# A transformer block on one core: the output projection of a batch among the attention units of the next

## The chip, the cores and the metric

One core of a Trainium2 chip runs the whole program. The metric is device time in microseconds, from one launch to its end. The kernel before takes 2309.95 us (median of 3 runs, 2309.15 to 2313.4).

## What is computed

One block of a conditioned transformer, all in float32, B = 8 batches of T = 512 tokens with D = 576 features, H = 16 heads of 36, hidden width 4 x 576 = 2304:

```python
mods = (silu(c) @ ada_w + ada_b)[:, None, :]
m0, m1, m2, m3, m4, m5 = jnp.split(mods, 6, axis=-1)
y = layer_norm(x) * (1.0 + m1) + m0
x = x + m2 * attention(y, qkv_w, qkv_b, out_w, out_b)   # softmax(q k^T / 6) v @ out_w + out_b
y = layer_norm(x) * (1.0 + m4) + m3
y = gelu(y @ w1 + b1, approximate=True)
x = x + m5 * (y @ w2 + b2)
```

## The kernel before

The precision of float32 comes from splitting. Every operand of a product is rounded to fp32r (the "hi" part, made on ACT) and the rest is kept as a second fp32r number (the "lo" part, made by DVE as value minus hi). A product is then three matmuls per 128 rows of the contraction: hi x hi, hi x lo, lo x hi. The last 64 of the 576 features fill a tile of 128 partitions twice, once for hi and once for lo weights, so the fifth contraction step needs two matmuls.

The program has a prologue (modulation vectors, attention weights split, first batch projected), then **stage A**, the attention of batch 0 to 7, then **stage B**, the MLP of batch 0 to 7. Each engine has its own instruction stream; semaphores with running counts tie them together. In stage A a loop `Fori(0, B - 1)` runs `body(b, True)` for batches 0 to 6 and `body(B - 1, False)` is the last.

**A batch of stage A is 32 units**, two for each head; a unit treats 256 of the 512 keys. In a unit PE makes two transposed score products `sct` (L1378), ACT takes exp of them (L786, `e_f`) and rounds (L797, `e_hi`), DVE makes `e_lo` (L1045; in odd units POOL makes half of it, L638), and in the next unit PE multiplies with `v_sb` into `pv` (`product`, four matmuls, L1330). After a head's two units ACT copies `pv` out (`head_out`, L751), PE transposes it back (`merge_head`, L1340), DVE takes the reciprocal of the denominator and sums hi and lo columns (`norm`, L991, L992), and POOL multiplies them into `attn` (`normalise_head`, L625, L630).

The exponent needs the row maxima before. For each group of four heads (a quarter q of the batch) sixteen score tiles (`scores`, L1244) are computed once more in the other orientation and reduced by DVE (`max_of`, L906); table `SCORE_TILES` puts 2 or 3 of them in each of the first six units of the quarter before. `maxima` (job M, L1253) turns them into four rows with -1 on the diagonal (`nident`); ACT rounds (L795), DVE makes the low part (`neg_low`, L912), and SP copies both rows into the stack `qs` (`load_neg`, L405), where they are two extra contraction rows.

**Jobs.** The other PE work of stage A is written as jobs in a table by unit (`unit_jobs`): `P c` projects a chunk of 128 features of q and k (14 matmuls of 512 columns, L1197), `V half t` projects v for 128 tokens (14 of 288 columns, L1226 to L1229), `T k` transposes 128 features of the normalised input (L1236), `M q` the maxima, `Y t half` the output projection (L1447 to L1450). They alternate over two PSUM banks `mm`; `bank_free` waits until the job two places back has been taken out. For P, ACT makes the high part (`chunk_hi`, L695) and DVE the low part (`chunk_low`, L892) into `dense`, SP writes both to DRAM (`write_chunk`, L380) and reads them back as stacks `qs` and `ks` for four heads (`load_stack`, L397, in two halves of two heads, six DMAs each). A half stack may be loaded when the units that used the stack before it have issued their `sct`.

After unit 31 comes the **flush**, with no attention unit beside it: chunk 7 of the next batch, the last product, heads 14 and 15, V(1,0), then, once POOL has finished all heads, `transpose_attn` (L1431, into banks of `scs` and `pv`), V(1,1), and eight Y jobs. ACT and DVE make `at_hi` and `at_lo` (L826, L1085); DVE multiplies each result by m2 (`times_m2`, L1097) and POOL adds it to `xt` (L663), which holds x + m2 * bias (made by POOL in units 20 to 27, L655); SP stores that to `x1` (L548).

The input of batch b+1 is loaded into `xt` at the start of batch b, its layer norm runs on DVE in units 3 to 7 (L868 to L881), with a copy of the last 64 features behind the 576 so that five transposes of 128 cover all, and T runs in units 8 to 11. After T the tile `xt` is loaded a second time with x for the residual.

In the last batch ACT and DVE also split the MLP's weights in pieces of 128 x 2304 (`piece_high` L771, `piece_low` L1000): each is loaded into one buffer `raw_b`, and SP waits for both parts of a piece before it loads the next (L418).

**Stage B** runs per batch 18 times `up` (14 matmuls, L1197) and `down` (24 matmuls, L1496, L1499) and five transposes of the next input (`transpose_b`, L1355).

Of the kernel before, what the change touches and what calls it, by code (L numbers as in the profile page):

```python
# [27 lines left out]
P = 128  # L28
EPS = 1e-6
# [3 lines left out]
DP = NK * P  # L33
# [13 lines left out]
RAW = E  # L47
# [3 lines left out]
def v_count(uses, half, t):  # L51


    place = half * NT + t
    if uses.jobs is PROLOGUE:
        return place
    return uses.b * 2 * NT + place + (0 if place >= NT + 2 else 2 * NT)


def p_batch(uses, c):  # L60

    if uses.jobs is PROLOGUE:
        return 0
    return uses.b if c == NC - 1 else uses.b + 1
# [27 lines left out]
def unit_jobs(has_next):  # L92

    jobs = {unit: [] for unit in range(UN)}
    jobs[1], jobs[2], jobs[4] = [("P", NC - 1)], [("V", 1, 2)], [("V", 1, 3)]
    if has_next:
        for k, unit in enumerate((8, 8, 9, 10, 11)):
            jobs[unit].append(("T", k))  # L100
    for q in range(NQ if has_next else NQ - 1):
        jobs[8 * q + 6].append(("M", (q + 1) % NQ))
    if has_next:
        for c, unit in enumerate((13, 15, 19, 21, 25, 27, 31)):
            jobs[unit].append(("P", c))
        for t, unit in enumerate((17, 22, 23, 29)):
            jobs[unit].append(("V", 0, t))

    jobs["flush"] = [("P", 7), ("V", 1, 0), ("V", 1, 1)] if has_next else []
    for t in range(NT):  # L110
        jobs["flush"] += [("Y", t, 0), ("Y", t, 1)]
    return jobs


def in_order(jobs):
    return [j for k in list(range(UN)) + ["flush"] for j in jobs[k]]


V_FIRST = [(0, t) for t in range(NT)] + [(1, 0), (1, 1)]
PROLOGUE = ([("T", k) for k in range(NK)] + [("P", c) for c in range(NC - 2)]  # L120
            + [("V",) + v for v in V_FIRST] + [("M", 0), ("P", NC - 2)])
JOBS = {True: unit_jobs(True), False: unit_jobs(False)}
N_BODY = len(in_order(JOBS[True]))
assert N_BODY % 2 == 0 and len(PROLOGUE) % 2 == 0


SCORE_TILES = {0: (0, 1), 1: (2, 3, 4), 2: (5, 6, 7), 3: (8, 9, 10), 4: (11, 12, 13), 5: (14, 15)}
N_SCORE = HQ * NT
SCORES_WITH_V = 3
PIECE_UNITS = (7, 15, 22, 25, 28)  # L130
PIECE_CHUNKS = (1, 5, 9, 13)


class Uses:


    def __init__(self, first, jobs, b=0):
        self.first, self.jobs, self.b = first, jobs, b
# [5 lines left out]
    def before(self, job):  # L144

        earlier = [j for j in self.jobs[:self.jobs.index(job)] if self.bank(j) == self.bank(job)]
        return earlier[-1] if earlier else None
# [6 lines left out]
def body_uses(b, has_next):  # L154
    return Uses(b * N_BODY + len(PROLOGUE), in_order(JOBS[has_next]), b)


def conditioned_block(nc, x, cond_t, wqk, bqk, wv, bv, wo, bo, w1, b1, w2, b2, ada_w, ada_b, out):
# [19 lines left out]
    small_at = lay.at  # L178
    nident = lay.tile("nident", [P, P])
    bqk_sb = lay.tile("bqk_sb", [P, NC])  # L180
    rowmax = lay.tile("rowmax", [P, NT, H])
    rden = lay.tile("rden", [P, 4, NT, 1])
    negmax = lay.tile("negmax", [HQ, 2, T], F32R)
    small_end = weights_at = lay.at
# [4 lines left out]
    y_hi = lay.tile("y_hi", [P, NK, T], F32R)  # L189
    y_lo = lay.tile("y_lo", [P, NK, T], F32R)  # L190
    y_tmp = lay.tile("y_tmp", [P, 2, T])
    dense = lay.tile("dense", [P, 2, 2, T], F32R)

    v_at = lay.at
    v_sb = lay.tile("v_sb", [P, NT, H, VW], F32R)
    v_end = lay.at
    wo_hi = lay.tile("wo_hi", [P, NK, D], F32R)
    wo_lo = lay.tile("wo_lo", [P, NK - 1, D], F32R)
    attn = lay.tile("attn", [P, NT, DP])
    xt = lay.tile("xt", [P, NT, DP])  # L200
# [67 lines left out]
    def w2_part(j, part):

        m, i = divmod(j, 4)  # L270
        return w2_pieces[m][:, i, part, :] if m < len(w2_pieces) else w2_last[2 * i + part][:, :]
# [9 lines left out]
    def at_psum(t, part):  # L281
# [27 lines left out]
    scaled = sem("scaled")  # L309
# [15 lines left out]
    neg_hi = sem("neg_hi")  # L325
# [15 lines left out]
    at_done = sem("at_done")  # L341
    yb_done = sem("yb_done")
    r_add = sem("r_add")
    x1_out = sem("x1_out")
    sp_steps = sem("sp_steps")
# [3 lines left out]
        "raw w_hi w_lo mm_full xn_in xr_in modt_in m5_in chain var_done rstd_done c5_done"  # L349
        " scaled xhat_done ztmp_done zhi_done z_done g_done hhi_done h_done m2_done yo_done"  # L350
# [25 lines left out]
    def _(sp):  # L376
# [24 lines left out]
        def load_neg(count, q):  # L401

            sp.wait_ge(neg_done, count)
            for n in range(2):
                sp.dma_start(f32(qs[q % 2][3 * HD + n:3 * HD + n + 1, :, :]), f32(negmax[:, n, :])  # L405
                             ).then_inc(rows_in[q % 2], 16)

        def load_x(b, done):
            for t in range(NT):
                sp.dma_start(xt[:, t, 0:D], x[b, t * P:(t + 1) * P, :]).then_inc(done, 16)  # L410


        def load_piece(n):


            if n > 0:
                sp.wait_ge(sems_b["w_hi"], n)
                sp.wait_ge(sems_b["w_lo"], n)  # L418
            raw_in = sems_b["raw"]
            if n < 4:  # L420
                sp.dma_start(raw_b[:, :], w1[n * P:(n + 1) * P, :]).then_inc(raw_in, 16)
            elif n == 4:
                sp.dma_start(raw_b[0:TAIL, :], w1[4 * P:D, :]).then_inc(raw_in, 16)
                sp.dma_start(raw_b[TAIL:P, :], w1[4 * P:D, :]).then_inc(raw_in, 16)
            else:
                j = 4 * (n - 5)
                m = min(4, NJ - j)
                sp.dma_start(raw_b[:, 0:m * D].rearrange("p (j n) -> p j n", n=D),
                             w2[j * P:(j + m) * P, :].rearrange("(j p) n -> p j n", p=P)).then_inc(raw_in, 16)

        def load_x1(b):
            for t in range(NT):
                sp.dma_start(xn[:, t, 0:D], x1[b, t * P:(t + 1) * P, :]).then_inc(sems_b["xn_in"], 16)
# [5 lines left out]
        sp.sem_inc(x1_out, 16)  # L439
# [39 lines left out]
        sp.wait_ge(s_const, 7)  # L479
# [4 lines left out]
        sp.wait_ge(s_const, 8)  # L484
# [7 lines left out]
        def body(b, has_next):  # L492
            if has_next:
                sp.wait_ge(x1_out, b * 64 + 16)
                load_x(b + 1, xn_in)
                sp.wait_ge(y_done, b * NK + NK)
                gather_mod(sp, 0, b + 1, modt_in)
            write_chunk(b, NC - 1)
            if not has_next:

                for i in range(2):
                    sp.wait_ge(dense_out[i], slot_writes(b, NC - 1 - i) + 16)
                load_piece(0)

            load_stack(b, 2, 0, b * UN)
            load_neg(b * NQ + 2, 1)
            load_stack(b, 2, 1, b * UN)
            if has_next:

                sp.wait_ge(mm_full, body_uses(b, has_next).full(("T", NK - 1)))  # L510
            sp.wait_ge(x1_out, b * 64 + 16)
            load_x(b, xr_in)
            sp.dma_start(m2_sb[:, :], mods[2, b].partition_broadcast(P)).then_inc(m2_in, 16)
            sp.dma_start(c2_sb[:, :], bias_o.partition_broadcast(P)).then_inc(m2_in, 16)
            if not has_next:
                load_piece(1)
            load_stack(b, 3, 0, b * UN + 8)
            if has_next:
                write_chunk(b + 1, 0)
            load_neg(b * NQ + 3, 2)  # L520
            if has_next:
                write_chunk(b + 1, 1)
            load_stack(b, 3, 1, b * UN + 8)
            if has_next:
# [3 lines left out]
            else:  # L528
                load_piece(2)
            load_neg(b * NQ + 4, 3)  # L530
            if has_next:
# [4 lines left out]
                load_neg(b * NQ + 5, 0)  # L536
                write_chunk(b + 1, 6)
                load_stack(b + 1, 1, 1, b * UN + 24)
                write_chunk(b + 1, 7)
            else:  # L540
                load_piece(3)
                sp.wait_ge(sct_full, b * UN + 24 + 1)
                load_x1(0)
                for n in range(4, 7):
# [1015 lines left out]
```

## Time and profile before

| | us |
|---|---|
| median of 3 runs | 2309.95 |
| the profiled execution | 2307.99 |
| its span, first to last instruction | 2306.2 |
| prologue, up to the first unit | 131.26 |
| batches 0 to 6 of stage A | 151.25 to 152.54 each |
| batch 7 of stage A | 151.65 |
| stage B | 960.51 |
| PE busy over the span | 2120.8 (92%) |
| mean granted clock | 0.969 of 2.4 GHz |

The engines are PE (TensorE), PEld (its weight loads), DVE (VectorE), ACT (ScalarE), POOL (GpSimd) and SP (SyncE, which here issues every DMA). A matmul's busy time is longer than its place in the stream, since matmuls overlap: the distance between starts is what one costs. Granted clock 1.00 is 2.4 GHz, 0.50 is 1.2 GHz. A wait is put down to the instruction that released it.

### The profile page before, as it was taken

Reading aid. Unit: us, or ns where it says so; the run is one execution under the profiler, and the core shown is the slowest. Engines: PE = TensorE matmul, PEld = TensorE weight load, DVE = VectorE, ACT = ScalarE, POOL = GpSimd, SP = SyncE. Lnnn points to the kernel's source line nnn. Section 1 sums busy time; section 2 is a strip of 40 time slices with the busy share of each in tenths; the row PEclk is TensorE's granted clock in tenths of the full one; section 3 lists DMA queues with packets and bytes.
Section 4 is the critical chain, followed back from the end, with each engine's and each line's share of the span. In section 5 each row is a group of like instructions: output and inputs, shape, how many; then the busy total and the mean of one; then the engine's idle time right before and its main releaser. Section 6 shows DMA issues by size and latency. Waiting matters only on the chain.

```text
span 2306.2 us, 34637 instructions
## 1 busy us (share of the span) xinstructions
PE 2120.8 (92%) x11708; PEld 1745.8 (76%) x11708; DVE 1164.7 (51%) x1996; ACT 1032.4 (45%) x1338; POOL 463.3 (20%) x429
## 2 busy tenths in 40 slices
PE   5879989889899898998997699999999999999998
PEld 2457757767677577775784389898989898989897
DVE  3377588586775876858758723222222222222211
ACT  2157477475674764756747722323222322222321
POOL 0013324223232242332422500110101010101010
PEclk8999999999999999999999699999999999999999
DMA  8424233333243333323334221202020201011000
GB/s 262 144 71 130 89 116 107 100 108 105 82 137 106 104 102 98 120 95 101 113 111 128 83 83 54 81 1 72 0 72 0 72 0 59 12 32 39 21 32 21
DMA packets 117891, 188.19 MB, mean 82 GB/s; under 512 B 33402, under 2 KB 33402, under 8 KB 117164
## 3 DMA queue, kind: packets, MB, share of 16 engines
q1 hardware_dynamic: 117812, 187.30, 26.1%
q8 instruction: 30, 0.49, 0.1%
q14 instruction: 49, 0.40, 0.1%
HBM read 129.99 MB, written 56.74 MB: 81 GB/s over the span
## 4 chain that ended last, share of the span: by engine, by line
PE 46%; DVE 4%; ACT 2%; issue 1%; DMA 0%; POOL 0%; DVEq 0%; SPq 0%; POOLq 0%; ACTq 0%
PE mm L1197 20%; PE pv L1496 9%; PE scs L1499 6%; PE sct L1499 6%; PE pv L1330 1%; PE mm L1447 1%; DVE rowmax L906 1%; DVE e_lo L1045 1%; PE scs L1244 1%; PE sct L1378 1%; PE mm L1226 1%; PE mm L1355 1%; ACT w_hi L771 0%; DVE xr L1135 0%; DVE c_sb L1132 0%
## 5 line engine op out<-in xcount | busy, mean ns | idle before, releaser
L1121 DVE TENSOR_TENSOR h_lo<-g_f,h_hi 128x512 fp32r<-128x512 f32 x144 | 104.6, 726 | 683.2 <-ACT h_hi L846 683.2
L843 ACT ACTIVATE g_f<-mm,b_sb 128x512 f32<-128x512 f32 x144 | 99.2, 689 | 674.3 <-PE mm L1197 674.3
L906 DVE TENSOR_REDUCE rowmax<-scs 128x1 f32<-128x512 f32 x512 | 338.6, 682 | 89.9 <-PE scs L1244 89.8
L786 ACT ACTIVATE e_f<-sct 128x1024 f32<-128x1024 f32 x256 | 260.5, 1017 | 175.0 <-PE sct L1378 175.0
L638 POOL TENSOR_TENSOR e_lo<-e_f,e_hi 128x512 fp32r<-128x512 f32 x128 | 184.9, 1444 | 665.0 <-ACT e_hi L797 665.0
L1045 DVE TENSOR_TENSOR e_lo<-e_f,e_hi 128x1024 fp32r<-128x1024 f32 (+1 forms) x256 | 287.5, 1123 | 57.9 <-ACT e_hi L797 57.4
L1197 PE MATMUL mm<-z_hi,w_hi 128*128 128x512 f32 x720 | 283.0, 393 | 7.1 <-DVE z_lo L1024 6.5
L1197 PE MATMUL mm<-z_lo,w_hi 128*128 128x512 f32 x720 | 281.8, 391 | 0.0
L1496 PE MATMUL pv<-w_piece,h_hi 128*128 128x256 f32 x1024 | 280.6, 281 | 1.3 <-DVE h_lo L1121 1.3
L1244 PE MATMUL scs<-ks,qs 108*128 108x512 f32 x512 | 211.5, 438 | 68.6 <-DVE rowmax L906 68.6
L797 ACT ACTIVATE e_hi<-e_f 128x1024 fp32r<-128x1024 f32 x256 | 270.8, 1058 | 7.1
L1197 PE MATMUL mm<-z_hi,w_lo 128*128 128x512 f32 x576 | 224.2, 389 | 0.0
L1496 PEld LDWEIGHTS pv<-w_piece,h_hi 128*128 128x128 f32 x1024 | 195.5, 191 | 8.7 <-issue 2.1
L1378 PE MATMUL sct<-qs,ks 110*128 110x512 f32 x512 | 168.7, 411 | 13.8 <-DMA qs<-negmax 8.1
L1330 PE MATMUL pv<-e_lo,v_sb 128*74 128x512 f32 x512 | 168.3, 411 | 14.1 <-DVE e_lo L1045 13.6
L1244 PEld LDWEIGHTS scs<-ks,qs 108*128 108x128 f32 x512 | 98.8, 195 | 107.3 <-DVE rowmax L906 93.6
L1330 PE MATMUL pv<-e_hi,v_sb 128*74 128x512 f32 x512 | 168.6, 412 | 2.2 <-DVE o_sum L992 2.2
L1197 PEld LDWEIGHTS mm<-z_hi,w_hi 128*128 128x128 f32 x720 | 135.7, 188 | 34.7 <-DVE z_lo L1024 9.5
L1197 PEld LDWEIGHTS mm<-z_lo,w_hi 128*128 128x128 f32 x720 | 135.2, 188 | 22.9
L1499 PE MATMUL scs<-w_piece,h_hi 128*128 128x320 f32 x512 | 148.1, 312 | 0.0
L1499 PE MATMUL sct<-w_piece,h_hi 128*128 128x320 f32 x512 | 148.0, 312 | 0.0
L592 POOL TENSOR_TENSOR rstd<-moments,eps_half 128x4 f32<-128x4 f32 x16 | 3.2, 202 | 715.9 <-DVE moments L872 715.9
(145 smaller groups left out, 4319.2 us busy)
## 6 DMA issues: line engine op xcount, KB each, us to landing
qk_scr<-dense SPq DMA_DIRECT2D x72, 512.0 KB, 3.1
qs<-qk_scr SPq DMA_DIRECT2D x192, 144.0 KB
ks<-qk_scr SPq DMA_DIRECT2D x192, 144.0 KB
xt<-in_x SPq DMA_DIRECT2D x64, 288.0 KB, 3.7
x<-xt SPq DMA_DIRECT2D x32, 288.0 KB, 2.1
raw_b<-in_w SPq DMA_DIRECT2D x8, 1152.0 KB, 5.3
xn<-x SPq DMA_DIRECT2D x32, 288.0 KB, 6.1
xr<-x SPq DMA_DIRECT2D x32, 288.0 KB, 5.6
```

The costliest lines, as they stand in the source:

```text
L638: pool.tensor_tensor(e_lo[:, 1, T:], e_f[:, 1, T:], f32(e_hi[:, 1, T:]), ALU.subtract).then_inc(elo_pool, 1)
L786: act.activation(e_f[:, unit % 2, :].rearrange("p (k t) -> p k t", k=2), sct[:, :, :], ACT.Exp, scale=SCALE).then_inc(sct_free, 1)
L797: act.activation(e_hi[:, unit % 2, :], e_f[:, unit % 2, :], ACT.Copy).then_inc(ehi_done, 1)
L906: dve.tensor_reduce(rowmax[:, t, q * HQ + i:q * HQ + i + 1], scs[:, tile % 2, :], AX_X, ALU.max).then_inc(scs_free, 1)
L1045: dve.tensor_tensor(e_lo[:, unit % 2, cols], e_f[:, unit % 2, cols], f32(e_hi[:, unit % 2, cols]), ALU.subtract).then_inc(elo_done, 1)
L1121: dve.tensor_tensor(h_lo[:, j % 2, :], g_f[:, j % 2, :], f32(h_hi[:, j % 2, :]), ALU.subtract).then_inc(s["h_done"], 1)
L1197: last = pe.matmul(acc, w(k), y(k), start=(k == 0 and n == 0), stop=(k == NK - 1 and n == 1))
L1244: pe.matmul(scs[:, tile % 2, :], qs[q % 2][0:3 * HD, i, t * P:(t + 1) * P], ks[q % 2][0:3 * HD, i, :], start=True, stop=True).then_inc(scs ...
L1330: last = pe.matmul(pv[h % 2][0:VW, :], v_sb[:, 2 * pair + kk, h, :], e[:, unit % 2, kk * T:(kk + 1) * T], start=(pair == 0 and kk == 0 and ...
L1378: last = pe.matmul(sct[:, kk, :], ks[par][:, h % HQ, kt * P:(kt + 1) * P], qs[par][:, h % HQ, :], start=True, stop=True)
L1496: pe.matmul(pair, lhs[:, j % 2, toks], w2_part(j, rhs)[:, 0:YA], start=(j == 0 and n == 0 and t % 2 == 0), stop=(j == NJ - 1 and n == 2), ...
L1499: last = pe.matmul(y_own[t][:, 0:YB], lhs[:, j % 2, toks], w2_part(j, rhs)[:, YA:D], start=(j == 0 and n == 0), stop=(j == NJ - 1 and n == 2))
```

## The change

- The loop of stage A gets three bodies: `first` (batch 0), `mid` (1 to 6) and `last` (7). The flush of `first` and `mid` is gone: chunk 7 goes into unit 29, chunk 8 into unit 0; product(31), heads 14 and 15 and the four V(1, t) go to units 0 to 4 of the next batch.
- The output projection of batch b-1 runs as jobs in batch b. `X t` transposes four 128-feature blocks of attn for 128 tokens, `XT i` the last 64 features of two token tiles, into the `mm` banks; ACT and DVE split them into `ax_hi`, `ax_lo`, `axt_hi`, `axt_lo`; `Y t half` follows in units 6 to 20. POOL's add goes into `res`, two tiles that SP loads with x and stores to `x1`. POOL normalises heads 0 to 13 of a batch from unit 15 on, when attn has been read; o_sum and rden hold six heads instead of four.
- Score tiles stand two to a unit in all units, from two units before the quarter that precedes theirs; DVE's reduction gives -max at once, `split_maxima` splits it into hi and lo columns, and M is four transposes of 128 x 8 into 8 rows, which ACT copies out in one piece.
- x of batch b+2 is loaded in unit 12 and normalised in units 18 to 31 of batch b. T stands in units 4 to 8. `y_f` takes the place of `y_tmp`, and y_lo is made in place.
- No copy of the last 64 features: `turn` transposes features 448 to 575, then the last 64 again into the first 64 rows, eight transposes for the fifth step. This holds for stage B too.
- The MLP's weights are loaded where their low part will stand, and split in place: w1 in ten pieces (units 6 to 27), the first piece of w2 in the flush of the last batch, after it the others in stage B.

The core of the diff, in parts; first the tables:

```diff
+        turns, chunks, values = (4, 5, 6, 7, 8), (11, 12, 16, 19, 23, 25, 27, 29), (17, 21, 24, 28)
+        for t in range(NT):
+            put(1 + t, "V", 0, 1, t)
+    if kind != "first":
+        for t, unit in enumerate((3, 8, 11, 15)):
+            put(unit, "X", t)
+        put(5, "XT", 0)
+        put(12, "XT", 1)
+        for n, unit in enumerate((6, 7, 9, 10, 13, 14, 18, 20)):
+            put(unit, "Y", n // 2, n % 2)
...
+PIECE_UNITS = (6, 9, 11, 12, 15, 16, 19, 21, 25, 27)
...
+LN_FIRST = {2: (0,), 3: (1,), 4: (2,), 5: (3,)}, {6: (0, 1), 7: (2, 3)}
+LN_NEXT = {18: (0,), 22: (1,), 25: (2,), 26: (3,)}, {30: (0, 1), 31: (2, 3)}
...
+    def turn(pe, dst, tile, k):
+
+        if k < NK - 1:
+            return pe.transpose(dst, tile[:, k * P:(k + 1) * P], ident[:, :])
+        pe.transpose(dst, tile[:, D - P:D], ident[:, :])
+        return pe.transpose(dst[0:TAIL, :], tile[:, 4 * P:D], ident[:, :])
```

SP's order in the body of a batch, from the point where the first rows of maxima are copied:

```diff
+            neg_rows(b, 1)
             load_stack(b, 2, 1, b * UN)
...
+            if kind != "first":
+                store_res(b - 1, 0)
+                load_res(b - 1, 2)
+                store_res(b - 1, 1)
+            if kind == "mid":
+                if ln:
+                    load_next(b + 2)
+                write_chunk(b + 1, 0)
             load_stack(b, 3, 0, b * UN + 8)
...
+                load_res(b - 1, 3)
...
+                write_chunk(b + 1, 1)
+            neg_rows(b, 2)
+            if kind != "first":
+                store_res(b - 1, 2)
...
             load_stack(b, 3, 1, b * UN + 8)
...
+                write_chunk(b + 1, 2)
                 load_stack(b + 1, 0, 0, b * UN + 16)
                 write_chunk(b + 1, 3)
...
+                if kind != "first":
+                    store_res(b - 1, 3)
+                neg_rows(b, 3)
```

POOL's heads and adds, DVE's maxima, and the wait of the first w2 pieces:

```diff
+                heads = {15: (0, 1), 16: (2,), 17: (3,), 18: (4,), 19: (5,), 20: (6,), 21: (7, 8), 23: (9,), 25: (10,),
+                         27: (11,), 29: (12,), 31: (13,)}
...
+                    if unit in (8, 11, 16, 21):
+                        t = (8, 11, 16, 21).index(unit)
+                        add_output(b - 1, t, res[:, t % 2, :])
...
+            dve.tensor_reduce(rowneg[:, t, q * HQ + i:q * HQ + i + 1], scs[:, tile % 2, :], AX_X, ALU.max,
+                              negate=True).then_inc(scs_free, 1)
...
+            dve.tensor_copy(neg_pair[:, :, 0, :], rowneg[:, :, heads]).then_inc(pair_hi, 1)
+            dve.wait_ge(pair_hi, count)
+            dve.tensor_tensor(neg_pair[:, :, 1, :], rowneg[:, :, heads], f32(neg_pair[:, :, 0, :]), ALU.subtract
+                              ).then_inc(pair_done, 1)
...
+                last = pe.transpose(mm[bank][0:2 * HQ, t * P:(t + 1) * P],
+                                    f32(neg_pair[:, t, :, :]).rearrange("p n h -> p (n h)"), ident[:, :])
...
+        sp.wait_ge(attn_done, B * H)
+        for i in range(2):
+            sp.wait_ge(res_out[i], B * 32 - 16)
+        for m in range(2):
+            load_w2(m)
```

## Rows read from the trace of the kernel before

**Rows 1.** The page, busy time, share of the span and instructions.

```profile
PE 2120.8 (92%) x11708; PEld 1745.8 (76%) x11708; DVE 1164.7 (51%) x1996; ACT 1032.4 (45%) x1338; POOL 463.3 (20%) x429
```

**Rows 2.** Windows by batch: length, busy PE, PEld, DVE, ACT, POOL; clock, DMA.

```profile
282.63:433.98 151.35, 137.71 (x744) 107.91 (x743) 110.01 (x190) 94.55 (x119) 47.85 (x45) 0.98 0.34 106
...
1194.04:1345.69 151.65, 119.28 (x524) 80.33 (x522) 114.53 (x166) 98.25 (x110) 54.31 (x45) 0.82 0.35 110
1345.69:2306.20 960.51, 941.12 (x5612) 852.07 (x5612) 231.44 (x420) 245.61 (x364) 69.56 (x55) 1.00 0.11 37
```

**Rows 3.** Waits of PE in the units of batch 1: us, times, longest.

```profile
PE scs L1244 <- DVE rowmax L906: 7.5, 7, 1.6
PE mm L1236 <- DVE xt L881: 1.8, 1, 1.8
PE sct L1378 <- DMA qs<-negmax: 1.0, 1, 1.0
```

**Rows 4.** Timeline of PE, end of batch 1: start, busy, [idle before].

```profile
402.92 0.64 PE L1378 MATMUL sct<-qs,ks 110*128 110x512 f32 x2
...
415.01 0.65 PE L1431 MATMUL scs<-ident,attn 128*128 128x128 f32 x4 [2.12 <-POOL attn L630]
...
433.98 0.63 PE L1378 MATMUL sct<-qs,ks 110*128 110x512 f32 x2
```

**Rows 5.** Windows, same columns, inside unit 8 of batch 1.

```profile
316.00:320.00 4.00, 3.93 (x14) 3.10 (x15) 2.48 (x5) 2.62 (x4) 0.00 (x0) 0.50 0.19 49
```

**Rows 6.** Timeline of PE: a Y product and transposes, then units 13 and 14.

```profile
268.54 0.29 PE L1447 MATMUL mm<-wo_hi,at_hi 128*128 128x288 f32 x1
...
270.40 0.60 PE L1431 MATMUL scs<-ident,attn 128*128 128x128 f32 x4
270.84 0.27 PE L1431 MATMUL pv<-ident,attn 128*128 128x128 f32 x1
...
335.85 0.63 PE L1378 MATMUL sct<-qs,ks 110*128 110x512 f32 x2
...
339.77 0.64 PE L1378 MATMUL sct<-qs,ks 110*128 110x512 f32 x2
340.34 1.04 PE L1253 MATMUL mm<-nident,rowmax 128*4 128x128 f32 x8
```

**Rows 7.** Groups by line, batch 2: count, busy, mean ns, idle before.

```profile
L906 DVE TENSOR_REDUCE rowmax<-scs 128x1 f32<-128x512 f32 x64 | 42.3, 682 | 12.1 <-PE scs L1244 12.1
L797 ACT ACTIVATE e_hi<-e_f 128x1024 fp32r<-128x1024 f32 x32 | 33.9, 1058 | 0.9
L786 ACT ACTIVATE e_f<-sct 128x1024 f32<-128x1024 f32 x32 | 32.6, 1018 | 22.0 <-PE sct L1378 22.0
...
L1045 DVE TENSOR_TENSOR e_lo<-e_f,e_hi 128x1024 fp32r<-128x1024 f32 x16 | 20.1, 1257 | 0.0
...
L663 POOL TENSOR_TENSOR xt<-xt,resid_tmp 128x576 f32<-128x576 f32 x4 | 5.7, 1428 | 17.0 <-DVE resid_tmp L1097 17.0
...
L1097 DVE TENSOR_TENSOR resid_tmp<-mm,m_sb 128x288 f32<-128x288 f32 x8 | 3.7, 458 | 8.7 <-PE mm L1450 7.1 <-POOL xt L663 1.6
...
L1085 DVE TENSOR_TENSOR at_lo<-scs,at_hi 128x512 fp32r<-128x512 f32 x4 | 2.8, 690 | 3.7 <-ACT at_hi L826 3.7
```

**Rows 8.** Timeline of the last batch, POOL's add and DVE's e_lo.

```profile
1287.51 3.72 POOL L655 TENSOR_TENSOR xt<-xt,c_sb 128x576 f32<-128x576 f32 x1
...
1290.32 1.99 DVE L1045 TENSOR_TENSOR e_lo<-e_f,e_hi 128x1024 fp32r<-128x1024 f32 x1
```

**Rows 9.** Timeline of SP's queue, half of a half stack issued.

```profile
447.45 1.21 SPq L397 DMA_DIRECT2D ks<-qk_scr  x3
```

**Rows 10.** The page's DMA issues, and the last batch's groups by line.

```profile
raw_b<-in_w SPq DMA_DIRECT2D x8, 1152.0 KB, 5.3
...
L771 ACT ACTIVATE w_hi<-raw_b 128x2304 fp32r<-128x2304 f32 x5 | 10.6, 2114 | 0.4 <-DMA raw_b<-in_w 0.4
L1000 DVE TENSOR_TENSOR w_lo<-raw_b,w_hi 128x2304 fp32r<-128x2304 f32 x4 | 10.4, 2607 | 4.1 <-ACT w_hi L771 4.0
```

More of the change, by code:

```diff
@@ L28 @@
 P = 128
+NO = 6
 EPS = 1e-6
@@ new lines, with begun_early @@
+JOBS = {kind: unit_jobs(kind) for kind in ("first", "mid", "last")}
+N_FIRST, N_MID = len(in_order(JOBS["first"])), len(in_order(JOBS["mid"]))
+X_ORDER = [j for j in in_order(JOBS["mid"]) if j[0] in ("X", "XT")]
+assert N_FIRST % 2 == 0 and N_MID % 2 == 0 and len(PROLOGUE) % 2 == 0
+assert in_order(JOBS["first"])[-2:] == in_order(JOBS["mid"])[-2:]
+def begun_early(kind):
+    place = {j: u for u in range(UN) for j in JOBS[kind][u]}
+    jobs = in_order(JOBS[kind])
+    early = set()
+    for j in jobs:
+        n = jobs.index(j)
+        two_back = place.get(jobs[n - 2], -UN) if n >= 2 else -UN
+        assert j[0] == "O" or two_back < place[j] or jobs[n - 2][0] == "M", (kind, j)
+        if j[0] == "P" and place[j] > 0 and two_back <= place[j] - 2 and place[("T", NK - 1)] <= place[j] - 2:
+            early.add(j)
+    return early
@@ new lines, with score_tiles @@
+EARLY = {kind: begun_early(kind) if kind != "last" else set() for kind in JOBS}
+def score_tiles(kind):
+    tiles = {unit: [] for unit in range(UN)}
+    for q in range(1, NQ + 2):
+        if kind == "last" and q >= NQ:
+            continue
+        for tile in range(N_SCORE):
+            unit = 8 * q - 10 + tile // 2
+            if kind == "first" and q == 1:
+                unit = (0, 0, 0, 1, 1, 1, 2, 2, 2, 3, 3, 3, 4, 4, 5, 5)[tile]
+            if 0 <= unit < UN:
+                tiles[unit].append((q, tile))
+    return tiles
@@ L668, in _ @@
+        body(0, "first")
+        with pool.Fori(1, B - 2) as b:
+            body(b, "mid")
+        body(B - 2, "mid", ln=False)
+        body(B - 1, "last")
         pool.wait_ge(r_add, NT * B + 1)
@@ L803, in body @@
                     elif job[0] == "T":
                         modulate(b + 1, job[1], uses)
+                    elif job[0] in ("X", "XT"):
+                        turned_high(job, uses)
+                if unit == 0 and kind != "first":
+                    head_out(b - 1, H - 1)
                 if unit % 2 == 0 and unit >= 2:
                     head_out(b, unit // 2 - 1)
-                if not has_next and unit in PIECE_UNITS:
+                if kind == "last" and unit in PIECE_UNITS:
@@ L831, in _ @@
[L831 to L832 removed]
+                if t == 1:
+                    piece_high(N_W1)
+        body(0, "first")
+        with act.Fori(1, B - 1) as b:
+            body(b, "mid")
+        body(B - 1, "last")
+        act.wait_ge(at_hi_done, 2 * NT)
         act.sem_inc(a_over, 1)
@@ L1354, in transpose_b, with body, some_scores @@
             for t in range(NT):
-                last = pe.transpose(mm[bank][:, t * P:(t + 1) * P], xn[:, t, k * P:(k + 1) * P], ident[:, :])
+                last = turn(pe, mm[bank][:, t * P:(t + 1) * P], xn[:, t, :], k)
             last.then_inc(sems_b["mm_full"], 1)
-        def body(b, has_next):
-            uses = body_uses(b, has_next)
-            tiles, nq, sn = (), 0, 0
+        def body(b, kind):
+            uses = body_uses(b, kind)
+            def some_scores(some):
+                for q, tile in some:
+                    if tile in (0, N_SCORE // 2) and not (kind == "first" and q == 1):
+                        pe.wait_ge(stack_in[q % 2][tile // (N_SCORE // 2)], b * 192 + 96 * (q // 2) + 96)
+                    scores((b * NQ + q) * N_SCORE + tile, q % NQ, tile)
+            if kind == "first":
+                for half in range(2):
+                    pe.wait_ge(stack_in[1][half], 96)
             for unit in range(UN):
```

936 lines of the change are left out of this document (518 added, 418 removed).

## The prediction

> **What bounds the kernel now.** I read the page's busy times first: PE is busy 92% of the span [rows 1]. That is a mean over two stages, so the next view is the table of windows, cut where a batch's first scores start [rows 2]. Attention takes 151.4 us a batch for seven batches (151.25 to 152.54; the row of batch 1 stands for them), the last one 151.65, and the MLP takes 960.5 us with PE busy 941. The MLP has 19 us to give and the change leaves its loop alone; the gain must come from attention, where PE is busy 138 of 151 us and DVE 110.
>
> Then the waits of PE inside the 32 units of one batch [rows 3]. PE waits 11.5 us there (7.5 on the row maxima, 1.8 on the normalised input, 1.0 on the -max rows, and 0.9 and 0.3 in two smaller groups), all but 0.8 of it in units 0 to 12, where it has few jobs. From unit 13 on, where projections fill the units, it waits for almost nothing.
>
> Third, the end of a batch [rows 4]. Unit 31 starts at 402.92 and the next batch at 433.98: 31.06 us, of which the unit's own work is some 1.8, so **29.3 us a batch** run with no attention unit beside them. PE is the only busy engine there, and stands 2.1 us for the last heads. The clock fell in unit 8 [rows 5]: after the two waits for -max rows and xt the granted clock was 0.50 (1.2 GHz) for 4 us and about 0.76 on both sides of it. The batch's mean clock is 0.98 [rows 2], so this costs 0.02 x 151 = 3 us.
>
> **What the change does to a middle batch.** PE's prices first [rows 6]. Unit 13 holds 17 matmuls of 512 columns in 3.92 us: 0.2306 each. A product of 14 with 288 columns (V or Y) takes 1.86, four transposes 0.44, the four fp32 products of the maxima (eight instructions) 1.04.
> From 151.4, per middle batch:
> - Taken out: the flush, 29.3.
> - Put back into units: one chunk (14 x 0.2306 = 3.2), last product 0.9 and two head merges 0.6, two V products 3.7, eight Y products 14.9, attention transposes 20 + 4 for the overlapped tail = 2.6. Together +25.9.
> - The maxima: four transposes at 0.44 for 1.04, four times: -2.4. DVE splits a 128 x 16 block before instead of 4 x 512 after (0.67), hidden beside scores. I cost a split at 0.3, bounds 0 and 0.7.
> - T(4) turns its tail separately: +0.4. The tail copies on DVE go, off the path.
> - PE's 11.5 us of waits: their cause is DVE's three maxima in a unit (3 x 0.68 = 2.0) against little PE work. Two tiles in every unit and Y, X, T, V in units 1 to 10 cover them; the input is normalised a batch ahead. -11.5.
> - Half clock behind those waits: -3.
> - **New waits.** All jobs alternate over two PSUM banks, and a job's bank comes free only when DVE has done its low part, behind the tile-1 maximum and e_lo of the unit. I laid the 32 units out with the durations of [rows 6, 7]: exp and its rounding 1.02 and 1.06 on ACT, then on DVE e_lo 1.26, a maximum 0.68, a low part 0.46 to 0.7. DVE needs up to 4.7 us in units 4 to 8, where two jobs stand in a unit. PE then waits: unit 5 0.9 (XT0 for V), unit 6 1.1 (maxima for XT0), unit 7 0.9 (Y for Y), unit 8 0.3, unit 9 1.9 (Y of tile 1 for its own X low part), units 11 to 13 2.0, units 14 to 30 0.7, unit 31 1.6, where LN's two normalisations delay e_lo. Together +9.4; bounds 4 (DVE keeps up: its busy time, 110, stays under PE's 130) and 15.
> Sum: 151.4 - 29.3 + 25.9 - 2.4 + 0.4 - 11.5 - 3.0 + 9.4 = 140.9. Counting PE's work directly (64 tiles, 128 unit products, 64 sct, 9 P, 8 V, 8 Y, transposes) gives 129.8 + 9.4 = 139.2. Between the two I take **140**.
>
> Moved with them are POOL's adds of the output (1.43 each [rows 7]): they ran in the flush beside an idle DVE and now stand in units 8, 11, 16, 21. The trace of the last batch shows both ways: an add of c2 took 3.72 and an e_lo of DVE 1.99 when they overlapped two-input work [rows 8]. I price 0.7 for a batch in the 140. The Trainium skill's "GPSIMD Engine Reference" (Specifications) says the engine shares SBUF interfaces with VectorE and contends when DVE has two SBUF inputs; by that rule alone each of the four adds could lengthen by 2.3 and DVE likewise, and a batch would be some 5 us dearer. By these rows the trace agrees that it occurs, though most adds keep 1.43.
>
> **SP's queue** gets new items ahead of the stacks: load_m2, load_res, store_res (waiting for POOL), load_next (eight DMAs). A half stack is six issues, 1.21 us for three [rows 9], and lands some 3 later (an estimate: 1152 KB lands in 5.3 [rows 10], a half stack has 864); it is now wanted two units sooner. Stack 3 half 0 goes behind store_res(1) and load_next: issued at 60.9 in my layout, landed at 66, wanted at 68. Half 1 goes behind store_res(2), which waits for POOL in unit 16: issued 78.7, landed 84, wanted 84.2. So: no wait, with 0 to 2 us to spare; half 0 of the others has 5 or more.
>
> **The first batch** loses the flush (29.3) and gains one chunk (3.2), 4 score tiles (0.9) and 3 of bank and layer-norm waits; its sparse units 1 to 13 stay bound by DVE. Half clock goes too: 151.4 - 29.3 + 3.2 + 0.9 + 3 - 1 = 128.2. It normalises two inputs instead of one on a DVE that bounds those units, so I take 130. **Batches 1 to 6**: six times 140, less 1 in batch 6, which has no load or layer norm ahead: 839, against 911.4. **The last batch** keeps its own flush and takes Y and X of batch 6 and two V. DVE gets 8 x 0.46 + 4 x 0.69 + 1.6 = 8 more and 3.8 less (maxima, tail copies); at its present share (114.5 of 151.65 [rows 2]) that is +5.6 us. Bounds: nothing, if it all fills idle time, and +21, PE's added work. The first w2 piece can load only when the last head is out: 5.3 us of load, then 2.1 on ACT and 2.6 on DVE [rows 10] ahead of the first times_m2, beside two output products; +3. POOL's four c2 adds bunch in units 28 to 31, +2; tail transposes +1. I take +12.
> **The MLP**: T of the fifth chunk is eight transposes for four, +0.4 for each of 7 batches, right on the wait for z: +3. In-place weights spare waits of SP that held nobody. The prologue: same within 0.5.
>
> Sum against the profiled execution (span 2306.2, time 2308.0): -21.4 (first) - 72.4 (six) + 12 + 3 = -78.8, so 2229.2; the median of the runs lies 2.0 higher, at 2309.95, so **2231**.
>
> **Rivals.**
> 1. *PE is the only bound.* If DVE's low parts come in time, a middle batch costs 134, the first 126, and the last grows by 5: -25.4 - 107.4 + 5 + 3 = -125, so 2185, and 2192 with a few small waits. For it: units 13 to 31 run without a wait today. Against: no unit today holds two jobs.
> 2. *Contention and the clock.* Waits of 2 us stay in units 5 to 13 and the clock falls behind them as in [rows 5]; DVE pays for POOL's adds. 3 + 4 more a batch: 147, first 135, last +16: -16.4 - 29.4 + 19 = -27, so 2283. For it: all waits of units 5 to 13 lie close together. Against: a mean clock of 0.98 [rows 2] leaves room for one such fall in a batch, though PE waits eleven times in its units. The Trainium skill, "TensorE: Matmul & The Clock Gate" (Part 4: PE-mode transpose), says transposes do not count as busy for the clock; by it units 3 to 12, with 44 of them, are the ones at risk. No row isolates that.
> 3. *Slower: SP's queue.* If POOL's adds slip, store_res(1), (2) and (3) hold back the stack loads behind them and PE stands at units 14, 18 and 24, each time for issue and landing (5 to 6 us) and then at 1.2 GHz (3): 19 us a batch. Six batches: 114 - 79 = +35, so 2345. It decides from 13 us of such waits a batch. Against: the store is 2 us early for one and just in time for the other, and a late one slips by its own lateness only.
> 4. *The flush is not overlapped*: PE still stands at the loop's boundary, or DVE's queue takes all back; 2306 to 2314. Against: no wait shows at the boundary today [rows 4].
>
> **Numbers.** Forecast 0.60, rival 1 0.15, rival 2 0.17, rival 3 0.05, rival 4 0.03. 0.2% (4.6 us) is about what a measurement of this kernel can tell from no change. Faster 0.92, same 0.03, slower 0.05. The range reaches into rivals 1 and 2: 2194 to 2275.
>
> **What would show it.** Middle batches of 138 to 142 us between first scores; PE's waits before XT, M1, Y and P in units 5 to 13 put down to DVE's low parts; no wait on qs<-negmax; granted clock 0.99 or more in middle batches; the last batch 160 to 167. PE waits on stack DMAs at units 14 or 18, or clock 0.95, would make it wrong.

## The result and the profile after

The changed kernel takes 2301.26 us (median of 7 runs, 2296.38 to 2306.39), the kernel before 2309.91: a ratio of 0.9964, 95% interval 0.995 to 0.9977. It is 0.36% faster where 3.4% was forecast, and 26 us above the end of the range. The profiled execution took 2298.93 us, span 2297.1.

The windows of the kernel after, cut at a batch's first scores as in [rows 2]: the first batch, batch 3, the last batch, the MLP.

```profile
129.65:266.46 136.81, 118.47 (x562) 86.99 (x563) 103.39 (x183) 90.03 (x108) 30.59 (x32) 0.95 0.34 103
565.27:715.41 150.14, 137.75 (x735) 108.68 (x735) 106.47 (x188) 94.19 (x117) 45.64 (x43) 0.98 0.34 107
1158.90:1330.95 172.05, 133.88 (x692) 102.09 (x691) 119.91 (x188) 103.23 (x125) 66.39 (x55) 0.88 0.37 117
1330.95:2297.10 966.15, 950.62 (x5640) 854.36 (x5640) 225.95 (x392) 245.76 (x364) 69.12 (x55) 1.00 0.11 37
```

Batch 3 is nearly as long as a batch of before. The six middle batches last 892.4 us (266.46 to 1158.90) against 911.4: -19 where -72.4 was forecast. The first gives 14.6 of a forecast 21.4, the last costs 20.4 for 12, the MLP 5.6 for 3, the prologue gives 1.6. That sums to -9.

PE's waits over the whole kernel (us, times, longest):

```profile
PE scs L1487 <- DMA ks<-qk_scr: 25.1, 13, 5.6
PE sct L1624 <- issue: 19.4, 6, 4.2
PE mm L1496 <- DVE neg_pair L1115: 16.4, 24, 2.2
...
PE scs L1487 <- DVE rowneg L1104: 9.3, 14, 1.3
...
PE mm L1477 <- DVE ax_lo L1123: 8.1, 7, 2.3
...
PE sct L1624 <- DMA qs<-negmax: 5.0, 3, 2.2
```

The two longest are new. The row maxima, 7.5 us in one batch before [rows 3], are 9.3 over all eight. The bank wait for ax_lo is about 1 us a batch, as laid out. What was not laid out is a wait on the stack DMAs and one put down to "issue": PE stands, and neither an engine nor a DMA of the program holds it.

**The issue wait** comes where PE's loop over middle batches jumps back: five times, 2.99 to 4.16 us each, 17.5 in all (the sixth, 1.8, is ahead of the first unit). Timeline of PE, end of batch 3 and start of batch 4:

```profile
711.53 0.69 PE L1574 MATMUL pv<-e_lo,v_sb 128*74 128x512 f32 x2 [0.16 <-DVE e_lo L1278]
715.41 0.72 PE L1624 MATMUL sct<-qs,ks 110*128 110x512 f32 x2 [3.19 <-issue]
...
718.62 0.63 PE L1416 MATMUL mm<-y_lo,wqk_hi 128*128 128x512 f32 x1
719.05 0.58 PE L1416 MATMUL mm<-y_hi,wqk_lo 128*128 128x512 f32 x1
719.47 0.40 PE L1416 MATMUL mm<-y_hi,wqk_hi 128*128 128x512 f32 x1
719.71 0.40 PE L1416 MATMUL mm<-y_lo,wqk_hi 128*128 128x512 f32 x1
```

Read the starts: after the 3.19 us the matmuls of 512 columns are 0.43 apart, and from 719.47 on 0.24. The window of those 4 us has the granted clock:

```profile
715.41:719.41 4.00, 4.00 (x13) 3.26 (x14) 1.16 (x4) 2.08 (x2) 0.43 (x1) 0.58 0.16 45
```

0.58 is mostly 1.2 GHz, and it costs some 2 us more. Entering the loop from batch 0, and leaving it for the last batch, there is no such wait (unit 31 lasts 2.46 us there, 5.82 here). In the kernel before there is none at the jump either: the last Y product starts at 433.85 and the next batch's scores at 433.98 [rows 4].

**The stack waits.** SP's queue in batch 3, and PE at unit 14:

```profile
622.51 0.35 SPq L511 DMA_DIRECT2D x<-res  x1
623.13 1.88 SPq L501 DMA_DIRECT2D xt<-in_x  x4
625.19 0.95 SPq L441 DMA_DIRECT2D modt<-mods  x2
626.33 1.69 SPq L443 DMA_DIRECT2D modt<-mods  x1
628.12 0.64 SPq L444 DMA_DIRECT2D modt<-mods  x1
629.05 0.41 SPq L471 DMA_DIRECT2D qk_scr<-dense  x1
630.09 1.35 SPq L488 DMA_DIRECT2D qs<-qk_scr  x3
631.63 1.21 SPq L488 DMA_DIRECT2D ks<-qk_scr  x3
```

```profile
637.15 0.50 PE L1487 MATMUL scs<-ks,qs 108*128 108x512 f32 x1 [1.12 <-DMA ks<-qk_scr]
```

The store of the residual at 622.51 had stood 12.5 us for POOL's add, the longest of SP's waits in this batch. Behind it input rows, modulation rows and a chunk go out ahead of the half stack, 7.6 us from the store to its first issue; from there to PE's start pass 7.1 us. The worst is in the first batch, where the second half stands behind chunk 1, projected in unit 16:

```profile
207.69 0.79 PE L1487 MATMUL scs<-ks,qs 108*128 108x512 f32 x1 [5.64 <-DMA ks<-qk_scr]
```

### The profile page after: what moved, and what is told of

It is laid out like the page before. It is cut to its first block and busy times, and to the rows that moved or that the text cites. A ratio compares the mean times of both kernels' runs of the same rounds, so it can differ in the third digit from the quotient of the medians.

```text
span 2297.1 us, 33641 instructions
## 1 busy us (share of the span) xinstructions
PE 2114.6 (92%) x11676; PEld 1741.1 (76%) x11676; DVE 1133.7 (49%) x1955; ACT 1031.0 (45%) x1329; POOL 444.6 (19%) x411
## 5 line engine op out<-in xcount | busy, mean ns | idle before, releaser
L1104 DVE TENSOR_REDUCE rowneg<-scs 128x1 f32<-128x512 f32 x512 | 346.9, 684 | 302.1 <-PE scs L1487 300.5
L799 POOL TENSOR_TENSOR e_lo<-e_f,e_hi 128x512 fp32r<-128x512 f32 x128 | 168.7, 1318 | 749.2 <-ACT e_hi L996 749.2
L1278 DVE TENSOR_TENSOR e_lo<-e_f,e_hi 128x1024 fp32r<-128x1024 f32 (+1 forms) x256 | 269.8, 1054 | 4.4 <-ACT e_hi L996 4.3
L1487 PE MATMUL scs<-ks,qs 108*128 108x512 f32 x512 | 219.3, 435 | 35.0 <-DMA ks<-qk_scr 25.1
L1574 PE MATMUL pv<-e_hi,v_sb 128*74 128x512 f32 x512 | 163.2, 400 | 4.0 <-DVE o_sum L1217 3.9
L1416 PE MATMUL mm<-y_hi,wqk_hi 128*128 128x512 f32 x360 | 148.7, 413 | 5.0 <-DVE resid_tmp L1137 2.6
L943 ACT ACTIVATE pv_f<-pv 74x512 f32<-74x512 f32 x128 | 75.7, 592 | 159.8 <-PE pv L1574 159.6
```

Of the source, the lines that this page charges most:

```text
L799: pool.tensor_tensor(e_lo[:, 1, T:], e_f[:, 1, T:], f32(e_hi[:, 1, T:]), ALU.subtract).then_inc(elo_pool, 1)
L1104: dve.tensor_reduce(rowneg[:, t, q * HQ + i:q * HQ + i + 1], scs[:, tile % 2, :], AX_X, ALU.max, negate=True).then_inc(scs_free, 1)
L1278: dve.tensor_tensor(e_lo[:, unit % 2, cols], e_f[:, unit % 2, cols], f32(e_hi[:, unit % 2, cols]), ALU.subtract).then_inc(elo_done, 1)
L1416: last = pe.matmul(acc, w(k), y(k), start=(k == 0 and n == 0), stop=(k == NK - 1 and n == 1))
L1487: pe.matmul(scs[:, tile % 2, :], qs[q % 2][0:3 * HD, i, t * P:(t + 1) * P], ks[q % 2][0:3 * HD, i, :], start=True, stop=True).then_inc(scs ...
L1574: last = pe.matmul(pv[h % 2][0:VW, :], v_sb[:, 2 * pair + kk, h, :], e[:, unit % 2, kk * T:(kk + 1) * T], start=(pair == 0 and kk == 0 and ...
```

## Experiments

Runs sent together share their runs of the kernel before (e1 to e4, e5 to e8, e9 to e11). Ratios are to that kernel.

**e1: 64-byte alignment.** The modulation rows and rstd share one tile:

```
-    rstd = lay.tile("rstd", [P, NT])
-    modt = lay.tile("modt", [P, 2, NK])
+    pair = lay.tile("modt", [P, 2 * NK + NT])
+    modt = pair[:, 0:2 * NK].rearrange("p (n k) -> p n k", k=NK)
+    rstd = pair[:, 2 * NK:2 * NK + NT]
```

> Edit: two of the small tiles share one, so that every large SBUF tile begins 32 bytes lower, at a multiple of 64 bytes as in the kernel before (now each begins 32 bytes past one). Theory (the tiles' place slows the matmuls that read them): the MLP's up matmuls go back from 0.233 us apart to 0.2285, its eight batches from 966 to about 958-960 us, and the whole is 8 to 15 us faster than the kernel after (about 2290). Rival (the spacing comes from something else, such as the engines' traffic): spacing stays 0.233 and the time stays within 2 us of 2301.

Measured: 2305.88 us, 0.9979 (0.9964 to 0.9995); up matmuls still 0.233 us apart. The theory fell: it is not alignment to 64 bytes.

**e2: TensorE's middle batches written out.**

```
-        with pe.Fori(1, B - 1) as b:
+        for b in range(1, B - 1):
             body(b, "mid")
```

> Edit: TensorE's six middle batches are written out one after the other instead of in a loop; every other engine keeps its loop. Theory (TensorE's jump back at the end of a middle batch now falls where nothing is queued behind it, costs 3 to 4 us of standing, and then half-clock work): unit 31 of batches 1 to 5 goes from about 5.8 to 2.5 us and unit 0 of batches 2 to 6 from 7.1-7.8 to 5.4, five times about 5 us, so the whole is about 25 us faster (2276). Rival (another engine is late at the boundary): the idle time before the first score tile of a batch stays, and the time stays at 2301.

Measured: 2272.06 us, 0.9826 (0.9801 to 0.9851), 29.2 under the kernel after. In the profiled executions the six middle batches fall by 25.2 us, from 892.4 to 867.3. The same place in its timeline:

```profile
703.77 0.68 PE L1574 MATMUL pv<-e_lo,v_sb 128*74 128x512 f32 x2 [0.16 <-DVE e_lo L1278]
704.29 0.72 PE L1624 MATMUL sct<-qs,ks 110*128 110x512 f32 x2
...
705.93 0.39 PE L1416 MATMUL mm<-y_lo,wqk_hi 128*128 128x512 f32 x1
706.15 0.39 PE L1416 MATMUL mm<-y_hi,wqk_lo 128*128 128x512 f32 x1
```

No idle time, and matmuls at full spacing at once. Unit 31 lasts 2.45 us, the unit 0 behind it 5.78 (5.82 and 7.08 in the kernel after). The stack waits are untouched (26.9 us).

**e3: SP's order.** The middle of SP's body becomes (same calls, new order):

```
load_stack(b, 3, 0, b * UN + 8)
if kind != "first":
    store_res(b - 1, 1)
    load_res(b - 1, 3)
if kind == "first" or kind == "mid" and ln:
    load_next(b + 2)
...
if kind == "mid":
    write_chunk(b + 1, 0)
    write_chunk(b + 1, 1)
neg_rows(b, 2)
if kind == "first":
    write_chunk(b + 1, 0)
load_stack(b, 3, 1, b * UN + 8)
if kind == "first":
    write_chunk(b + 1, 1)
else:
    store_res(b - 1, 2)
```

In the last batch neg_rows(b, 3) also comes ahead of store_res(b - 1, 3).

> Edit: only the order of SyncE's DMAs in the middle of a batch: both halves of stack 3 and the maxima's rows go ahead of the input rows, of chunks 0 and 1 of the next batch, and of the stores of the residual, which they stood behind. Theory (the stacks come late because of what stands ahead of them in SP's queue): unit 18 of the first batch goes from 11.3 to about 5.5 us, of the middle ones from 7.3 to 5.4, of the last from 11.9 to about 6; unit 14 of batches 1 to 5 from 8.1 to 5.3; the six middle batches gain some 3 to 5 us each, first and last 6 to 8 each, the whole 30 to 40 us (2262 to 2271). Rival (the landing of a DMA is itself slow there, for the traffic): the waits on ks and qs stay within 1 us of what they are and the time falls by under 10 us.

Measured: 2262.55 us, 0.9792 (0.9766 to 0.9818), 38.7 under the kernel after. PE's waits no longer have a row for ks or qs, and the issue wait is on top. In the profiled execution the first batch lasts 130.5 us, the six middle ones 874.3, the last 163.7: 32.8 less than in the kernel after.

```profile
PE sct L1622 <- issue: 21.0, 6, 4.9
```

In SP's queue the half stack goes out ahead of the input rows:

```profile
607.29 1.27 SPq L488 DMA_DIRECT2D qs<-qk_scr  x3
608.74 1.21 SPq L488 DMA_DIRECT2D ks<-qk_scr  x3
612.14 0.38 SPq L511 DMA_DIRECT2D x<-res  x1
...
615.20 1.98 SPq L501 DMA_DIRECT2D xt<-in_x  x4
```

**e4: the three together.**

> The three edits together. If they are the three causes and independent, the gains add up: about 2301 - 10 - 25 - 33 = 2233, near the predicted 2231. If one wait stands behind another, the sum falls short: over 2250.

Measured: 2236.83 us, 0.969 (0.9666 to 0.9714). 2301.3 - 29.2 - 38.7 = 2233.4: the two gains add up within 4 us, about the spread of these medians. First batch, a middle one, last, MLP:

```profile
132.73:259.74 127.01, 115.67 (x563) 84.65 (x564) 102.47 (x183) 89.79 (x108) 31.06 (x32) 0.99 0.36 111
541.45:682.30 140.85, 133.89 (x736) 105.78 (x735) 106.98 (x189) 94.25 (x118) 46.23 (x43) 1.00 0.36 115
1104.72:1266.00 161.28, 131.08 (x691) 99.31 (x690) 119.79 (x188) 102.93 (x125) 66.54 (x55) 0.90 0.40 124
1266.00:2232.00 966.00, 950.67 (x5640) 854.35 (x5640) 226.13 (x392) 245.88 (x364) 69.10 (x55) 1.00 0.11 37
```

All six middle batches last 140.8 to 140.9 us.

**e5: the same unrolling in the kernel before** (its Fori over seven batches written out).

> The kernel before, with TensorE's loop over seven batches written out, as in e2. Theory (the jump back costs only where TensorE has nothing queued behind it; in the kernel before the flush's products stand ahead of the jump and hide it): within 5 us of the kernel before, 2305 to 2313. Rival (every jump back of TensorE costs 3 to 4 us and more at half clock): seven jumps, 20 to 30 us faster, about 2283.

Measured: 2311.55 us, 0.9993 (0.9981 to 1.0006): nothing. The jump is in both kernels, and costs only in the kernel after. The expectation gives as the reason that the flush's products, queued ahead of the jump, hide it. The profiles give another. Each page counts the packets that bring instructions (queue, packets, MB, share); here are the kernel before, e5, the kernel after and e2:

```profile
q8 instruction: 30, 0.49, 0.1%
q8 instruction: 65, 1.06, 0.2%
q8 instruction: 81, 1.33, 0.2%
q8 instruction: 65, 1.06, 0.2%
```

A packet is 16 KB. e5 and e2 change only TensorE's program and leave the other instruction queue at its 49 and 66 packets, so q8 brings TensorE's instructions. Writing the loop out adds 35 packets to the kernel before; had each pass been fetched anew, it would have added none. The packets' times say the same: from 268.8 to 1196.9 us, six passes and their jumps, the kernel before fetches nothing. The kernel after fetches nine packets from each jump to the next. In all ten issue waits at jumps, five in its trace and five in e3's, one such packet starts, 2.5 to 3.3 us before PE goes on. So in the kernel before there was no fetch to hide. Why its loop is not fetched again, though a pass has about as many instructions (744 matmuls, for 735), stays open, and no run here shows whether queued products would hide a fetch.

**e6: place of the operands.** The tile neg_pair (128 bytes a partition) moves from ahead of the weights to just ahead of the stacks; unrolled and SP's order as in e3, without e1.

```
-    neg_pair = lay.tile("neg_pair", [P, NT, 2, HQ], F32R)
...
+    neg_pair = lay.tile("neg_pair", [P, NT, 2, HQ], F32R)
     stacks_at = lay.at
```

> The kernel after with the edits of e2 and e3, and one small tile moved from in front of the weights to behind them, so that w1 and z begin at the same byte modulo 256, as in the kernel before (in the kernel after and in e1 and e4 they stand 128 apart). Theory (the distance between a matmul's two operands in SBUF sets the 0.2285 or 0.233 us of the up matmuls): spacing 0.2285, the MLP 960 instead of 966 us, and the whole about 2229. Rival (the place plays no part): 0.233 stays and the whole is as e4's, about 2235.

Measured: 2227.64 us, 0.9643 (0.9619 to 0.9667). The up matmuls are 0.2285 apart, and from the first of them to the end pass 960.2 us, for 966.0 in e4. That difference is not all the edit's: e1, e2 and e3, with w1 and z 128 bytes apart like e4, took 963.1 to 963.5. Groups by line in an MLP stretch, e6 (up, then down of 320 columns):

```profile
L1414 PE MATMUL mm<-z_hi,w_lo 128*128 128x512 f32 x412 | 160.4, 389 | 0.0
...
L1726 PE MATMUL scs<-w_piece,h_hi 128*128 128x320 f32 x360 | 104.2, 312 | 0.0
```

The same of the kernel after, and of the kernel before:

```profile
L1416 PE MATMUL mm<-z_hi,w_lo 128*128 128x512 f32 x576 | 227.8, 395 | 0.0
...
L1728 PE MATMUL scs<-w_piece,h_hi 128*128 128x320 f32 x512 | 147.1, 310 | 0.0
```

```profile
L1197 PE MATMUL mm<-z_hi,w_lo 128*128 128x512 f32 x576 | 224.2, 389 | 0.0
...
L1499 PE MATMUL scs<-w_piece,h_hi 128*128 128x320 f32 x512 | 148.1, 312 | 0.0
```

In e6 w1 and z, and also w2 and h, begin at the same byte modulo 256, as in the kernel before, and both kinds of matmul have that kernel's durations again: up faster, down slower. The spacing of up is the same in every execution with the same placing; the duration of down is not quite (310 ns in the kernel after, 307 and 308 in e2 and e3, which leave every tile in its place).

**e7: the flush of the last batch.** It starts from the kernel after with e2 and e3:

```
             for k in range(NK):
                 transpose_b(0, k)
-            merge_head(b, H - 1)
+                if k == 2:
+                    merge_head(b, H - 1)
...
                 z_low(0, k)
-            norm(b, H - 1)
+                if k == 1:
+                    norm(b, H - 1)
...
-            piece_low(N_W1)
...
         dve.sem_inc(a_over, 1)
+        piece_low(N_W1)
```

> The kernel after with the edits of e2 and e3, and in the last batch's flush two moves: the last head is turned and summed between the MLP's input transposes instead of behind them, and VectorE's low half of w2's first piece (2.56 us) comes behind the output products instead of ahead of them. Theory (the flush stands on VectorE's order: 3.0 us for the last attn, 2.7 to 3.4 us for resid_tmp behind w_piece): the last batch from 161.3 to about 156 us, the whole about 2230. Rival (another chain, the transposes' copies or the clock, is just behind): under 2 us gained, 2234 or more.

Measured: 2225.97 us, 0.9624 (0.9602 to 0.9645); its last batch lasts 156.7 us, for 161.3 in e4. What it took away, from e4's timeline:

```profile
1240.70 0.43 POOL L761 TENSOR_TENSOR attn<-o_sum,rden 128x144 f32<-128x144 f32 x1 [8.46 <-DVE o_sum L1216]
1241.18 1.11 PE L450 MATMUL scs<-ident,attn 128*128 128x128 f32 x4 [3.01 <-POOL attn L761]
...
1248.81 2.56 DVE L1237 TENSOR_TENSOR w_piece<-raw_w,w_piece 128x2304 fp32r<-128x2304 f32 x1 [3.68 <-ACT w_piece L974]
...
1251.88 0.37 PE L1476 MATMUL mm<-wo_hi,at_hi 128*128 128x288 f32 x1 [2.66 <-DVE resid_tmp L1136]
```

PE's second wait ends with a product that DVE could only take up after its 2.56 us of w2. Both waits are gone in e7, and one of 2.75 us for the MLP's first h_lo has come: part of the gain is given back. The medians fall by 10.9 us from e4 to e7, more than the 4.6 of the last batch; e4 ran in another group of runs and holds e1's edit, and the spans of the two profiled executions are equal (2232.0 and 2231.7; the first batch lasted 130.4 us in e7's, for 127.0). So the flush is sized by its windows, and what the rest of the medians' difference is stays open.

**e8: e6 and e7 together.**

> The edits of e2, e3, e6 and e7 together. If both last edits hold: about 2224. If only the flush does: 2230. If neither: 2235, as e4.

Measured: 2224.66 us, 0.9615 (0.9593 to 0.9638), as expected for both. But it is only 1.3 us under e7 and 3 under e6, within the spread of each, so these medians don't separate the two edits.

**e9: the down matmuls too.** As e8, with neg_pair ahead of v_at instead of stacks_at.

> As e8, but the moved tile stands behind the attention weights and ahead of v instead of ahead of the stacks: w1 and z still begin at the same byte modulo 256, and w2 and h stand 128 apart again, as in e7. In e6 the down matmuls of 320 columns took 312 ns where w2 and h began at the same byte, and 308 in e7 where they stood 128 apart; the up matmuls 0.2285 us apart at the same byte, 0.233 at 128. Theory (each pair of operands counts by itself, and the two kinds want opposite distances): up 0.2285 and down 308 ns together, the MLP some 2 to 6 us shorter than e6's 960 and the whole about 2221. Rival (something else moved both): one of them goes with the other.

Measured: 2217.40 us, 0.9604 (0.9584 to 0.9623), the lowest median; as a ratio to the kernel before it is not apart from e8's 0.9615. The MLP lasts 957.5 us:

```profile
L1415 PE MATMUL mm<-z_hi,w_lo 128*128 128x512 f32 x412 | 160.9, 390 | 0.0
L1728 PE MATMUL sct<-w_piece,h_hi 128*128 128x320 f32 x364 | 104.0, 307 | 0.0
L1728 PE MATMUL scs<-w_piece,h_hi 128*128 128x320 f32 x364 | 102.6, 303 | 0.0
```

The two pairs can be set apart, but not as cleanly as thought: up is 0.2295 apart, not 0.2285, and down fell to 303 and 307 ns, below 308.

**e10: modulo 512.** As e9, and rowneg (256 bytes) moved along with neg_pair.

> As e9, with one more tile of 256 bytes moved from ahead of the weights to behind them: w1 and z at the same byte modulo 256 but 256 apart modulo 512 from where they stood. If only the byte modulo 256 counts: up stays 0.2285 and the time is e9's. If the distance modulo 512 or more counts: up goes to another value, 0.233 or more, and the time rises by some 8 us.

Measured: 2221.59 us, 0.9614 (0.9597 to 0.9631), with up and down at e9's durations. The distance of w1 and z modulo 512 shows no effect.

**e11: without the wait for x1.**

```
         act.wait_ge(a_over, 4)
-        act.wait_ge(x1_out, 64)
```

> As e9, without ScalarE's wait, ahead of the MLP's first gelu, for the last store of x1 to land (SyncE waits for the same stores before it loads what overwrites their tile). In e8 TensorE stands 2.90 us for h_lo there. Theory (that store's landing is what holds the first gelu): the wait goes to about 1 us, as in the kernel after, and the whole is 2 us faster than e9. Rival (the gelu follows its matmuls as it is): no change.

Measured: 2218.79 us, 0.9603 (0.9588 to 0.9617). PE's wait in e9 and in e11:

```profile
PE pv L1725 <- DVE h_lo L1341: 2.9, 1, 2.9
```

```profile
PE pv L1724 <- DVE h_lo L1340: 0.3, 1, 0.3
```

The wait went, and the MLP of the profiled execution took 954.7 us for 957.5. The medians don't show it: 2.6 us is less than the 4 us by which a first batch differs from one execution to the next.

## Why the prediction was wrong

**The middle batch was sized right in sum; two things stood beside it.** With the jump and SP's order mended (e4) it lasts 140.85 us at a granted clock of 1.00, for a forecast of 140 (sum 140.9). Inside the sum two terms offset each other: new waits were put at 9.4 and are 6.7 (batch 3 of e4), so the work is some 2.7 longer than summed, and 4 longer than the direct count of 129.8. That the total agrees within 1 us is in part luck. The first batch lasts 127.0 for 130, the last 161.3 for 163.7.

**Step that failed, one: SP's queue, "no wait, with 0 to 2 us to spare".** It cost 38.7 us by e3's median, 32.8 by its windows. Half 0 was laid out to be issued at 60.9 us of the batch; it went out at 64.8. The store ahead of it left at 57.2, when POOL's add was done, and the rows and the chunk behind that store took SP 7.6 us, single small modulation gathers up to 1.69. I gave 5.1 us from first issue to landing; 7.1 passed. And I laid out the middle batch alone: in the first, half 1 stood behind a chunk of unit 16, in the last behind store_res(2), which waits for POOL, and PE stood 5.64 and 5.1 us there. It is rival 3's mechanism, stores that wait for POOL ahead of the stacks, waits at units 14 and 18 and half-clock work behind them. Rival 3 priced it at 19 us a middle batch and gave it 0.05; by e3 the six middle batches lost 18 us in all (892.4 to 874.3), the first 6.3, the last 8.4. At "0 to 2 us to spare" with landing times only estimated, the stacks deserved more than 0.05, and a size between none and 19.

**Step that failed, two: TensorE's jump back was priced at nothing.** The sum has no term for it. It cost 29.2 us by e2's median and 25.2 by its windows, 5 to 6 us for each of five jumps: 3 to 4 us of standing, the rest 1.2 GHz behind it. Rival 4 names the place ("PE still stands at the loop's boundary") and dismisses it because "no wait shows at the boundary today [rows 4]". That was true of the kernel before, as e5 confirms, and did not carry over to a new loop: the old one was never fetched again, the new one on every pass. The Trainium skill, "Runtime: NRT & Kernel Launch" (Instruction fetch mechanics), says that a taken branch whose target is outside the fetched window stalls the engine until the target has been fetched. The traces agree with it: 2.99 to 4.91 us at each jump of the kernel after and e3, an instruction packet in each of these waits, and no wait there once the loop is written out. The Trainium skill's "Advanced Engine Details and Errata" (Control Flow Timing) puts a compare-and-branch at some 108 ns; that is not what this boundary costs, and the measurement decides.

**Smaller terms.** The MLP cost 5.6 for 3 in the profiled execution of the kernel after, but 2.6 to 3.0 in those of e1, e2 and e3, so the term of 3 came out, but by offset: each of the 2016 up matmuls is 0.004 us slower, some 8 us in all, for the operands' place, against faster down matmuls and shorter waits for z_lo. None of these was in the forecast. The last batch cost 20.4 for 12, of which 8.4 were SP's order. DVE's w2 piece, priced at part of 3 us ahead of the first times_m2, held PE 2.66 us in e4 as thought.

**Rival 2** has sizes near the measured ones (147, 135 and +16, for 148.7 on average, 136.8 and +20.4), but not by its mechanism: in e4 the same jobs, the transposes of units 3 to 12 with them, run at a granted clock of 1.00.

**What was said to show it.** Middle batches of 138 to 142 us, clock 0.99 and no wait on qs<-negmax did not come with the change (150.1, 0.98, 5.0 us in three waits) and did with e4. "PE waits on stack DMAs at units 14 or 18" was named as what would make it wrong, and is the larger part of what did. The jump was not on that list.

The sum closes: 2301.3 measured, less 29.2 and 38.7, is 2233.4, and both edits together, with e1's, measured 2236.8, for 2231 predicted.

## What to carry over

When a loop of the critical engine gets a new body, do not take the old loop's free jump for granted: compare the counts of instruction packets on the two pages, or write the loop out and measure. A wait that shows nowhere in the kernel before says nothing of a loop that is not written yet. Lay out an in-order DMA queue for the first and last pass as carefully as for the steady one, put what the critical engine wants next ahead of prefetches and of stores that wait for another engine, and treat "just in time" as late. When a total comes out right, check its terms one by one all the same.

## What was not expected of the hardware

- A jump back of TensorE can stand 2.99 to 4.91 us (kernel after and e3, with an instruction packet in each wait) and then runs at 1.2 GHz for most of some 4 us: 5 to 6 us a jump. In the kernel before, whose loop is not fetched again (30 packets, 65 written out), it costs nothing (0.9993).
- fp32r matmuls of 512 columns follow each other at 0.2285, 0.2295 or 0.233 us by the place of their two operands in SBUF. With w1 and z at the same byte modulo 256 they are faster (0.2285 in the kernel before and e6, 0.2295 in e9 and e10) than 128 bytes apart (0.233). The down matmuls of 320 columns took 312 ns at the same byte, 307 to 310 at 128 apart in the kernel after and e1 to e4 and e7, and 303 to 308 at 128 apart in e9 and e10. The MLP took 963.1 to 966.6 us in the profiled executions with w1 and z 128 apart, 957.5 to 962.2 in e6 and e8 to e10, where they are at the same byte; up to 3 us of that is a difference between executions. e9 shows that more than this one distance counts; the rule behind it stays open.
